# Edge sums of a graph layer: 128-column matmuls against four 32-column ones

## The edit

Each product with the selection matrix is split over the 128 stationary columns into four of 32, which write four quarters of the partitions of `ps3`. The three products per tile now take 1, 3 and 2 coefficient blocks (40, 120 and 80 columns) and write the six slots that are read; the three unused blocks are no longer computed. A group has 48 matmuls where it had 12.

```diff
+    COLS_AT_ONCE = 32
...
             def scatter_mm(s, r):
 
-                n = 3 * WIN
-                for col, lhs0, coef0 in ((0, 128, 1), (n, 0, 0), (2 * n, 256, 3)):
+                for slot, lhs0, coef0, coefs in ((2, 128, 3, 1), (3, 0, 0, 3), (6, 256, 3, 2)):
                     for tt in range(TG):
                         lo = (tt * 5 + coef0) * WIN
-                        mm = pe.matmul(ps3[:, s, col:col + n], xg[:, r, tt, lhs0:lhs0 + 128], sel[:, s, lo:lo + n],
-                                       start=(tt == 0), stop=(tt == TG - 1))
+                        for q in range(0, 128, COLS_AT_ONCE):
+                            mm = pe.matmul(ps3[q:q + COLS_AT_ONCE, s, slot * WIN:(slot + coefs) * WIN],
+                                           xg[:, r, tt, lhs0 + q:lhs0 + q + COLS_AT_ONCE], sel[:, s, lo:lo + coefs * WIN],
+                                           start=(tt == 0), stop=(tt == TG - 1))
                 return mm
```

## The computation

```python
def _forward(atom_feature, edge_vector, weights, edge_index):
    src, dst = (edge_index[0], edge_index[1])
    r = edge_vector / (jnp.linalg.norm(edge_vector, axis=-1, keepdims=True) + 1e-12)
    sh1 = SQ3 * r
    ...
    h0, h1 = _lin(h0, h1, lh0, lh1)
    sc = jax.nn.leaky_relu(h0) @ lsc * INV_MUL
    full = jnp.concatenate([sc, jnp.zeros((sc.shape[0], 3 * MUL), sc.dtype)], axis=-1)
    act = jax.nn.softmax(full, axis=-1)
    o0, o1 = _fctp(h0, h1, sh1, t2_00, t2_11, t2_01, t2_10)
    tp2_flat = jnp.concatenate([o0, o1.reshape(o1.shape[0], 3 * MUL)], axis=-1)
    msgs = act * tp2_flat
    agg = jax.ops.segment_sum(msgs, dst, num_segments=atom_feature.shape[0])
    return atom_feature + agg
```

## The kernel as it stood

| | |
|---|---|
| median of the runs | 1104.17 us |
| span of the profiled execution | 1101.0 us |
| TensorE matmul busy (PE) | 1034.4 us, 94% |
| TensorE weight load busy (PEld) | 988.1 us, 90% |
| VectorE busy (DVE) | 760.3 us, 69% |
| ScalarE busy (ACT) | 634.9 us, 58% |
| GpSimd busy (POOL) | 646.9 us, 59% |
| edge loop, first to last start of the sums | 84.9 to 593.6 us |

### One profiled run, no edit

One profiled execution on the slowest core, in us unless ns is written; L12 is line 12 of the kernel. 1 busy time (PEld: TensorE's weight loads), 2 busy tenths in 40 slices (PEclk: granted clock), 3 DMA queues, 4 the chain that ended last, 5 costly groups with the idle time before them and its releaser, 6 DMA issues.

```text
span 1101.0 us, 25901 instructions
## 1 busy us (share of the span) xinstructions
PE 1034.4 (94%) x8051; PEld 988.1 (90%) x8052; DVE 760.3 (69%) x1950; ACT 634.9 (58%) x1996; POOL 646.9 (59%) x730
## 2 busy tenths in 40 slices
PE   1679999999999999999999988999999999999996
PEld 1569999999999999999999967999999999999995
DVE  7999999999999999999996787333333333333331
ACT  4557655655555555555555758655665556655561
POOL 6777777777777777777742314345454444444442
PEclk9999999999999999999999999999999999999999
DMA  9433333333333333333320454862222122212221
GB/s 241 111 95 108 110 106 110 109 114 113 109 114 112 109 114 114 109 114 105 106 74 6 127 162 181 279 211 43 38 35 36 34 38 38 34 33 38 38 33 19
DMA packets 46215, 105.17 MB, mean 96 GB/s; under 512 B 13585, under 2 KB 24386, under 8 KB 43985
## 3 DMA queue, kind: packets, MB, share of 16 engines
q0 software_dynamic: 30720, 69.24, 25.5%
q1 hardware_dynamic: 15428, 35.09, 9.8%
q10 hardware_dynamic: 26, 0.33, 0.2%
HBM read 87.68 MB, written 16.94 MB: 95 GB/s over the span
## 4 chain that ended last, share of the span: by engine, by line
PE 57%; POOL 18%; issue 12%; DVE 8%; DMA 2%; ACT 1%; POOLq 0%; SPq 0%; DVEq 0%; ACTq 0%
PE ps L1060 18%; POOL xg L593 18%; PE ps L1074 17%; PE ps L881 8%; PE ps L814 2%; PE ps L861 1%; PE ps L801 1%; PE ps L934 1%; PE ps L1044 1%; DMA x_sb<-in_x 1%; DMA xg<-xn_rows,idx_st 1%; PE ps L930 1%; PE ps L846 1%; PE ps L931 1%; PE ps L959 1%
## 5 line engine op out<-in xcount | busy, mean ns | idle before, releaser
L593 POOL DMA_INDIRECT xg<-xn_rows,idx_st x416 | 407.5, 980 | 130.1 <-issue 122.4
L881 PE MATMUL ps<-sel,xg 128*128 128x120 f32 x2496 | 296.3, 275 | 0.1
L881 PEld LDWEIGHTS ps<-sel,xg 128*128 128x128 f32 x2496 | 286.8, 192 | 0.9 <-DVE sel L1692 0.3
L1437 ACT ACTIVATE ht_sb<-ps,b_cur 128x128 f32<-128x128 f32 x448 | 127.8, 368 | 170.8 <-PE ps L1060 170.8
L1060 PEld LDWEIGHTS ps<-xst,w_st 128*128 128x128 f32 x1792 | 208.7, 192 | 4.5 <-issue 1.7
L1060 PE MATMUL ps<-xst,w_st 128*128 128x128 f32 x1792 | 209.3, 275 | 1.1 <-ACT ht_sb L1437 1.1
L695 POOL DMA_INDIRECT out<-y_sb,put_st x56 | 108.9, 1944 | 158.6 <-DVE y_sb L2067 139.9
L1074 PE MATMUL ps<-w_sb,ht_sb 128*128 x880 | 198.9, 379 | 0.0
L1074 PEld LDWEIGHTS ps<-w_sb,ht_sb 128*128 128x128 f32 x880 | 163.6, 191 | 19.9
L1224 ACT ACTIVATE zt<-ps 128x512 f32<-128x512 f32 x104 | 62.2, 598 | 205.5 <-PE ps L801 205.5
L2064 DVE TENSOR_TENSOR y_sb<-ps,b_bc 128x256 f32<-128x256 f32 x55 | 23.4, 425 | 177.0 <-PE ps L1074 173.8
(11 more groups left out here) (311 smaller groups left out, 1389.7 us busy)
## 6 DMA issues: line engine op xcount, KB each, us to landing
w_sb<-in_L_ffn_W SPq DMA_DIRECT2D x16, 1024.0 KB, 7.0
xg<-xn_rows,idx_st POOLq DMA_INDIRECT x416, 2.8
x_sb<-in_x SPq DMA_DIRECT2D x5, 560.0 KB
xn_rows<-xn_sb SPq DMA_DIRECT2D x5, 560.0 KB
xn_t<-xn_rows SPq DMA_DIRECT2D x25, 112.0 KB
expert_in_rows<-xf_sb SPq DMA_DIRECT2D x12, 224.0 KB
out<-x_sb SPq DMA_DIRECT2D x12, 224.0 KB
b_bc<-in_L_ffn_b SPq DMA_DIRECT2D x1, 1024.0 KB, 5.2
```

The source lines that it names most:

```text
L593: pool.indirect_dma_start(xg[:, s, tt, M:M + D], None, xn_dram, bass.IndirectOffsetOnAxis(ap=idx_st[:, s, tt:tt + 1], axis=0)).then_inc(ma ...
L881: mm = pe.matmul(ps3[:, s, col:col + n], xg[:, r, tt, lhs0:lhs0 + 128], sel[:, s, lo:lo + n], start=(tt == 0), stop=(tt == TG - 1))
L1437: ins = act.activation(ht_sb[:, o % 2, c, :], h_of(c), ACT.Gelu, bias=b1_cur[:, o % 2, c:c + 1])
```

## Timing with the edit

The kernel now needs 2.4% more time.

The changed kernel takes 1131.7 us (median; 1128.18 to 1131.96) against 1104.15 us in the same session: a ratio of 1.0242, 95% interval 1.0229 to 1.0255. The forecast was 1138 us. The profiled execution has a span of 1129.8 us.

The account below looks back on a forecast made before the run. GpSimd (4.94 us per group) and TensorE (4.71 us a step) were taken to share the edge loop's bound. Sets unchanged at 112 ns plus 0.33 us emptying per group, times 104, add 34 us: 1138 us, range 1088 to 1400.

Parts of the forecast that it names:

- Two engines bound the loop: Edge loop: GpSimd at 4.94 us per group and TensorE at 4.71 us a step share the bound; faster sums gain little.
- A slower TensorE costs its full excess: Edge loop: TensorE has next to no slack, so a slower sum costs its full excess 104 times.
- Dropping streamed columns saves nothing while 128 stationary columns are loaded: Sums: below about 128 moving columns the stationary load sets the pace, so dropping 80 and 40 streamed columns saves nothing.
- The loads of the four quarters follow one another: Sums on TensorE: quarter loads run in sequence while their streams overlap, so a set of four costs 112 ns again.
- the forecast's rival for faster: Sums: all quarters' loads and streams run together, 1.7 us; the 27 us tail shrinks some 8 us; 1096 us; faster's chance 0.25.
- The array empties at both ends of the sums: TensorE, where full-width work meets quarter work: one emptying at each end, 0.16 us each, 0.33 us per group.
- The sum, 1138 us: Whole kernel: emptying of 0.33 us per group times 104 adds 34 us, giving 1138 us; chance of slower 0.65.

## Afterwards

### Why the time was right and the reason for it was not

The main cause of the 27.5 us is the length of TensorE's loop body. Splitting each sum into four made a turn of ten groups grow from 876 to 2,316 matmul and weight-load records. The old turn stayed in TensorE's instruction memory (one 16 KB block fetched between 200 and 500 us); the new one is fetched anew each turn (66 blocks), and each of the seven jumps back waits for it. TensorE stands still twice for about 3 us, its granted clock is at 1.2 GHz for some 7 us, and a step of 4.7 us takes 13. Of the delay at the last gather, 28.9 us, 18.2 came as idle time of GpSimd, mostly waits for ring buffers, and 10.6 as longer gathers, which collide with VectorE's products while VectorE lags. With TensorE's loop written out, so that it has no jumps, and the same quarters, the kernel took 1109.0 us beside 1105.3 for the kernel before; with the old sums and one long turn, a single such stall appeared and cost 3.1 us.

- Two engines bound the loop, GpSimd with 1.235 us a gather and TensorE with no slack; a faster sum gains little and a slower TensorE costs. This held, but left out a third: VectorE is busy 95 us of 100 in the kernel before, 4.7 us a group. Halves made the sums faster with no stall and GpSimd still did 80 gathers in 100 us; the kernel gained 0.26%.
- A slower TensorE costs its full excess. This was too simple. The stalls cost TensorE about 7 times 8.3, 58 us, and the end moved by 27.5: the ring of ten buffers lets GpSimd go on, and between the stalls TensorE and VectorE catch up at 4.76 us a group (sums from 163.49 to 196.81 us, seven groups) against GpSimd's 4.94. VectorE, busy 99% there, sets that pace, and not TensorE, busy 94%. The lag has a price of its own: with quarters for two products of three the stalls were shorter, GpSimd waited no longer for TensorE, and its gathers still took 11.8 us more, the whole delay of the last gather.
- Dropping streamed columns saves nothing while 128 stationary columns are loaded. This held: full-width sums with narrower streams took 1105.4 us against 1105.3.
- The loads of the four quarters follow one another, so that a set costs 112 ns as before. This is the step that failed. A group's sums took 1.81 us for 24 sets, 75 ns each. Eight sets each of 40, 120 and 80 columns at 0.88 ns a column make 1.70 us: the quarters' loads and streams overlap almost fully, and the streams alone account for 94% of the time. That was the forecast's rival for faster, and on TensorE it came true.
- The array empties at both ends of the sums, 0.33 us per group. The size was near: the transposes before the sums take 0.53 us to the start of the sums instead of 0.43, and the projection behind them 1.05 us instead of 0.90, 0.25 us together. The Trainium skill's "TensorEngine Tiling (Array Packing)", Key Properties, says that changing the tiling mode drains TensorE, and the trace agrees with these 0.25 us. It did not set the end, since the sums saved 0.87 us beside it.
- The sum, 1138 us, lay 6 us from the measured 1131.7 because 104 times a cost that was mostly not there came near seven times a cost that was not thought of. That is luck. The forecast counted the time of the new instructions and not their number.
- The forecast's way to faster had sums of 1.7 us, the stretch behind the last gather 8 us shorter, and 1096 us. It did not follow even without the stalls, with 1109.0 us written out and 1101.3 with halves: behind the last gather VectorE's `sel` paces the sums at 2.9 us a group, so that stretch shrank by about 2 us and not by 8.

### What to carry to other kernels

Before splitting an instruction inside a loop, count the instructions of one turn for that engine and look at the instruction queue in the page: a turn that was kept and now is fetched pays at every jump back, even if every instruction in it got cheaper. Look for stalls labelled "issue" that come once per turn, and try the written-out loop, a shorter turn or the coarser split (here halves, 1101 us). Ask too what else runs beside the engine that paces the loop: a stall elsewhere can shift two engines against each other, so that single operations of the pacing one get longer (`DMA_INDIRECT` of 1.41 and 1.74 us in place of 0.95) without any wait in the page. And ask first whether the engine that you relieve paces the loop; here GpSimd did, and sums a third shorter were worth at most 4 us.

### What was not expected of the hardware

- Column quarters in float32 overlap nearly completely: 96 records in 1.81 us, 19 ns apart, where full-width records start 112 ns apart.
- Sequential fetching of blocks does not hold TensorE up at that rate: 54 blocks in 300 us in the written-out version, without a wait in TensorE. That version still took 3.7 us more than the kernel before.
- A turn of 1,356 records was kept, one of 1,836 was not. A version with the latter fetched 51 blocks in the same 300 us.
- A standstill of about 3 us, or twice that, is followed by a stretch at half the clock: the sums behind it took 5.47 us instead of 2.84 in the old kernel with one long jump. Behind two of the seven shorter waits of the version with quarters for two products of three, 1.97 and 2.01 us, the sums took 2.59 us, close to their usual 2.50.
- A gather of GpSimd that starts while VectorE runs its 0.95 us product `prod` ends 1.76 to 1.79 us after that product began. This holds for 229 of 235 gathers that start within 0.8 us of the start of a product, between 100 and 600 us, in the eight traces of this document; the other six started within 0.03 us of it and took their usual 0.95. Nothing in the page calls this a wait; the gather's own record is longer. No run was made to test it.
